# First out-projection and the first turned rows of the mixing stage moved into the last attention group, with the entry of the mixing loop written out

### What is the reference?

```python
x = x + attn_a(layernorm(x))     # 16 heads of 16; itself residual + softmax(q k / 4) v @ w_out + b_out
x = x + layernorm(x) @ (ternary(w) * scale)          # "ffn"
x = x + attn_b(layernorm(x))     # projections, causal convolutions, per-token gradients of a small memory, gate
x = x + layernorm(x) @ (ternary(w) * scale)
```

### What does the change do?

The sums of the first three batches are inverted in two halves on VectorE, behind the maxima of group 14, and the heads of chunks 0 and 1 are loaded in group 14. In the last 24 pairs of the last group TensorE gets one unit of mixing work each: eight matmuls of the out-projection of chunk 0 in pairs 8 to 15, two units of four transposes in pairs 24 and 25. VectorE adds, takes statistics, normalises and writes the turned rows and their remainders; SyncE loads the heads of chunk 2 and GpSimd divides them. The loop of `mix` begins at iteration -1, what is left of the three iterations before it is written out, and GpSimd's ten memsets of memory states move from the entry to iteration 0. `rows_1` holds the buffers that both blocks use.

```diff
@@ -157,7 +157,7 @@
             sems.append(nc.alloc_semaphore("p1_" + name))
             return sems[-1]
-        hT, hT_lo = sb("hT", [P, 2, CH, CHUNK]), [sb(f"hT_lo{i}", [P, CH, CHUNK]) for i in range(2)]
+        hT, hT_lo = sb("hT", [P, 2, CH, CHUNK]), [rows_1["zT"], rows_1["zT_lo"]]
         wq = v_all[:, NG // 2:NG // 2 + 3].rearrange("p g k c -> p (g k c)").rearrange("p (g n) -> p g n", g=CH)
...
@@ -551,6 +551,10 @@
         o_taken, o_out = sem("o_taken"), [sem(f"o_stored{i}") for i in range(QC)]
         own, bias_added = sem("vector_steps"), sem("out_bias_added")
+        z = v_st[(NG - 3) % SLOTS][:].rearrange("p k g d -> p (k g d)").rearrange("p (i c) -> p i c", c=C)
+        out_ready, x1_ready, own_rows, passed, var_ready, dev_steps, rstd_ready, z_ready, z_turned, zT_ready = map(sem, (
+            "out_in_psum", "x1", "row_steps", "passed", "variance", "deviation_steps", "rstd", "z", "zT_in_psum", "zT"))
+
         early = slice(0, B - 1)
         sums, per_head = sb("sums", [2 * H * (B - 1), CHUNK]), 2
...
@@ -580,16 +584,19 @@
                 if not first:
                     store(g - 1, 1)
                 place_max(g, u, 1)
-                if last:
-                    sp.wait_ge(inverted, 1)
+                if inverses:
+                    sp.wait_ge(inverted, 2)
                     sp.dma_start(inverses_of(inverse, early, per_head), sums[:]).then_inc(inverse_out, 16)
                     sp.wait_ge(inverse_out, 16)
                     load_heads(sp, oT, inverse, heads, 0)
                     load_heads(sp, oT, inverse, heads, 1)
-                store(g, 0)
                 if not last:
+                    store(g, 0)
                     place_max(g + 1, (u + 1) % SLOTS, 0)
                 else:
+                    sp.wait_ge(out_ready, 2)
+                    load_heads(sp, oT, inverse, heads, 2)
+                    store(g, 0)
                     store(g, 1)
             place_max(0, 0, 0)
@@ -603,7 +610,7 @@
...
@@ -630,6 +637,9 @@
             pool.tensor_tensor(rows[:, ROW_GB:ROW_GB + 1], rows[:, ROW_GB:ROW_GB + 1], norm_g, ALU.mult).then_inc(bias_added, 1)
             divide_heads(pool, heads, 0)
             divide_heads(pool, heads, 1)
+            pool.wait_ge(var_ready, 1)
+            inverse_deviation(pool, Steps(pool, dev_steps), rows_1["mv"][:, 0, 0, :, 1], const, rows_1["tmp"][:, 0, 0], rows_1["rstd"][:, 0, 0], rstd_ready)
+            divide_heads(pool, heads, 2)
             pool.wait_ge(bias_added, NCH + 2)
             pool.wait_ge(heads["divided"], 2)
@@ -690,14 +700,39 @@
             for g in range(2):
                 maxima(g + 1, 0)
                 maxima(g + 1, 1)
+            def invert(k):
+                dve.wait_ge(sums_in, 16)
+                at = slice(k * CHUNK // 2, (k + 1) * CHUNK // 2)
+                dve.reciprocal(sums[:, at], sums[:, at]).then_inc(inverted, 1)
+
             for it in range(1, 5):
                 for u in range(3):
-                    maxima(3 * it + u, 0)
-                    maxima(3 * it + u, 1)
+                    for qc in range(QC):
+                        maxima(3 * it + u, qc)
+                        if 3 * it + u == NG - 2:
+                            invert(qc)
             maxima(NG - 1, 0)
             maxima(NG - 1, 1)
-            dve.wait_ge(sums_in, 16)
-            dve.reciprocal(sums[:], sums[:]).then_inc(inverted, 1)
+
+            def add_out(n):
+                for k in range(2):
+                    dve.wait_ge(out_ready, 2 * n + k + 1)
+                    x_k = x_all[:, TPC * n + 2 * k:TPC * n + 2 * k + 2]
+                    ins = dve.tensor_tensor(x_k, x_k, ps_m[:, n, k].rearrange("p (i c) -> p i c", c=C), ALU.add)
+                    ins.then_inc(x1_ready, 1)
+                dve.wait_ge(x1_ready, 2 * n + 2)
+                moments(dve, row_steps, x_all[:, TPC * n:TPC * n + TPC], rows_1["stats"][:, n, 0], rows_1["mv"][:, n, 0], var_ready, passed)
+
+            row_steps = Steps(dve, own_rows)
+            dve.wait_ge(bias_added, NCH)
+            add_out(0)
+            dve.wait_ge(rstd_ready, 1)
+            normalise(dve, x_all[:, 0:TPC], rows_1["mv"][:, 0, 0], rows_1["rstd"][:, 0, 0], z, z_ready)
+            dve.wait_ge(z_turned, 1)
+            scale, zT, zT_lo = const["ternary_scale"][:], rows_1["zT"], rows_1["zT_lo"]
+            dve.tensor_scalar(r32(zT[:]), ps_m[:, 0], scale, None, ALU.mult).then_inc(zT_ready, 1)
+            dve.wait_ge(zT_ready, 1)
+            dve.scalar_tensor_tensor(out=r32(zT_lo[:]), in0=ps_m[:, 0], scalar=scale, in1=zT[:], op0=ALU.mult, op1=ALU.subtract)
         @block.tensor
         def _(pe):
@@ -756,6 +791,26 @@
                     for i in range(2):
                         score_for_max(*to, i0 + 2 * pair + i)
+            def begin_mixing(unit):
+
+                if unit == 0:
+                    pe.wait_ge(m_taken, M_MMS // 2 * QC * NG)
+                    pe.wait_ge(heads["divided"], 1)
+                i, c = divmod(unit, CH)
+                if i < TPC:
+                    ins = pe.matmul(ps_m[:, 0, i // 2, i % 2 * C:(i % 2 + 1) * C], heads["o"][0][:, c, i * P:(i + 1) * P], const["w_out"][:, c],
+                                    start=c == 0, stop=c == CH - 1)
+                    if i % 2 and c == CH - 1:
+                        ins.then_inc(out_ready, 1)
+                elif 0 <= unit - Z_TURN < CH:
+                    pe.wait_ge(z_ready, 1)
+                    for j in range(TPC):
+                        ins = pe.transpose(ps_m[:, 0, c, j * P:(j + 1) * P], z[:, j, c * P:(c + 1) * P], const["ident"][:])
+                    if c == CH - 1:
+                        ins.then_inc(z_turned, 1)
+
+            OUT_BEGIN, Z_TURN = KT, 2 * KT
+
             def group(g, u, last=False, first=False):
                 nxt = (u + 1) % SLOTS
                 for qc in range(QC):
@@ -766,6 +821,8 @@
                             score(g, u, qc, kt, 2 * pair)
                             score(g, u, qc, kt, 2 * pair + 1)
                             scores_ahead(g, u, qc, kt, pair, last)
+                            if last and 2 * (KT * qc + kt) + pair >= OUT_BEGIN:
+                                begin_mixing(2 * (KT * qc + kt) + pair - OUT_BEGIN)
                             weigh_last(g, u, qc, kt, pair, first)
...
@@ -849,7 +905,7 @@
     states_zeroed, zTlo_ready, last_taken = sem("states_zeroed"), sem("zT_lo"), sem("last_columns")
     own_z, own_h, own_c, own_s, own_p, passed = map(sem, (
         "stats_z_steps", "stats_h_steps", "convolution_steps", "scan_steps", "pool_steps", "passed"))
-    ITERATIONS = range(-4, NCH)
+    ITERATIONS = range(-1, NCH)
     ZEROS = 2 * 4 + TPC + 2
     def x_of(n, lo=0, hi=TPC):
@@ -895,8 +951,9 @@
             load_heads(sp, oT, inverse, heads, n)
         sp.dma_start(late_sums[:], sums_of(oT, late, per_head)).then_inc(sums_moved, 16)
+        load(3)
         for it in ITERATIONS:
-            if it == -2:
+            if it == -1:
                 sp.wait_ge(inverted, 1)
                 sp.dma_start(inverses_of(inverse, late, per_head), late_sums[:]).then_inc(sums_moved, 16)
             if it == 1:
@@ -974,11 +1031,18 @@
             pool.wait_ge(var_ready, n + 1)
             inverse_deviation(pool, steps, mv[:, n % 2, k, :, 1], const, tmp[:, n % 2, k], rstd[:, n % 2, k], ready)
-
+        def clear_states():
+
+            pool.wait_ge(rstd_h, 3)
+            for k, tile in enumerate(states):
+                pool.memset(tile, 0.0).then_inc(states_zeroed, 1)
+                pool.wait_ge(states_zeroed, k + 1)
+
+        pool.sem_inc(rstd_z, 1)
         pool.wait_ge(zeros_set, ZEROS)
-        for k, tile in enumerate(states):
-            pool.memset(tile, 0.0).then_inc(states_zeroed, 1)
-            pool.wait_ge(states_zeroed, k + 1)
+        deviation(0, 1, var_h, rstd_h)
+        deviation(1, 0, var_z, rstd_z)
+        divide_heads(pool, heads, 3)
         for it in ITERATIONS:
             if valid(it + 3):
                 deviation(it + 3, 0, var_z, rstd_z)
@@ -988,6 +1052,8 @@
                 divide_heads(pool, heads, it + 5)
             if valid(it + 2):
                 deviation(it + 2, 1, var_h, rstd_h)
+            if it == 0:
+                clear_states()
             if valid(it) and it < NCH - 1:
                 memory_terms(pool, it)
@@ -1084,6 +1150,8 @@
             act.activation(hT[n % 2][:], ps_t[:], ACT.Copy).then_inc(hT_ready, 1)
         act.wait_ge(zeros_set, ZEROS)
+        copy_hT(0)
+        copy_zT(1)
         for it in ITERATIONS:
             if valid(it + 1):
                 project_copies(it + 1)
@@ -1190,9 +1258,18 @@
             dve.scalar_tensor_tensor(out=r32(zT_lo[:]), in0=ps_t[:], scalar=const["ternary_scale"][:], in1=zT[n % 2][:],
                                      op0=ALU.mult, op1=ALU.subtract).then_inc(zTlo_ready, 1)
+
+        dve.sem_inc(x1_ready, 2)
+        for sem_z in (var_z, z_ready, zT_ready, zTlo_ready):
```

(56 more changed lines are left out.)

### What did one profiled run look like?

One profiled execution on the slowest core, in us unless ns is written; L12 is line 12 of the kernel. 1 busy time (PEld: TensorE's weight loads), 2 busy tenths in 40 slices (PEclk: granted clock), 3 DMA queues, 4 the chain that ended last, 5 costly groups with the idle time before them and its releaser, 6 DMA issues. The chain is left out here.

```text
span 1157.8 us, 22154 instructions
## 1 busy us (share of the span) xinstructions
PE 1065.8 (92%) x8566; PEld 586.2 (51%) x8566; DVE 1000.0 (86%) x1467; ACT 809.4 (70%) x1655; POOL 244.0 (21%) x345
## 2 busy tenths in 40 slices
PE   5997799999999999999999999995799998999995
PEld 4885233333333333333333333334567765888984
DVE  7877999999999999999999999915499998569887
ACT  4462288888888888888888888880468686343443
POOL 6514300000000000000000000014234334565643
PEclk9997599999999999999999999997899997799998
DMA  7694404413431441343144230023134325634321
GB/s 270 159 338 162 55 13 75 67 33 54 67 57 31 75 67 33 54 67 60 27 75 67 41 54 12 20 91 95 37 111 141 116 79 166 191 84 133 102 74 54
DMA packets 87332, 101.55 MB, mean 88 GB/s; under 512 B 21884, under 2 KB 57212, under 8 KB 87228
## 3 DMA queue, kind: packets, MB, share of 16 engines
q1 hardware_dynamic: 86396, 98.56, 35.3%
q10 hardware_dynamic: 832, 1.58, 0.4%
HBM read 55.09 MB, written 43.88 MB: 85 GB/s over the span
## 5 line engine op out<-in xcount | busy, mean ns | idle before, releaser
L653 ACT ACTIVATE prob<-ps_s 128x512 f32<-128x512 f32 x1024 | 555.7, 597 | 115.1 <-PE ps_s L723 97.7
L674 DVE TENSOR_REDUCE maxes<-ps_m 128x2 f32<-128x1024 f32 x512 | 606.6, 1218 | 17.8 <-PE ps_m L712 14.6
L735 PE MATMUL ps_o<-prob,v_ones 128*32 128x256 f32 x4096 | 327.8, 392 | 7.8 <-issue 6.7
L723 PE MATMUL ps_s<-q_stack,k_stack 64*128 64x512 f32 x1024 | 261.0, 499 | 0.0
L712 PE MATMUL ps_m<-k_stack,q_stack 62*128 62x512 f32 x1024 | 219.2, 422 | 14.7 <-DVE maxes L674 11.0
L723 PEld LDWEIGHTS ps_s<-q_stack,k_stack 64*128 64x128 f32 x1024 | 99.7, 184 | 211.3 <-ACT prob L653 186.7
L735 PEld LDWEIGHTS ps_o<-prob,v_ones 128*32 128x32 f32 x4096 | 81.6, 108 | 191.6 <-issue 100.8
L615 POOL COPY v_ones<-v_all 128x512 f32<-128x512 f32 x16 | 9.8, 614 | 531.1 <-PE ps_o L735 531.1
L712 PEld LDWEIGHTS ps_m<-k_stack,q_stack 62*128 62x128 f32 x1024 | 101.0, 192 | 31.6 <-DVE maxes L674 23.5
L69 DVE BATCH_NORM_STATS2 p_stats<-x_all 128x6 f32<-128x256 f32 x124 | 43.5, 413 | 6.7 <-DMA x_all<-in_x_dram 5.9
L1138 DVE TENSOR_TENSOR x_all<-x_all,p_a 128x512 f32<-128x512 f32 x16 | 10.9, 681 | 42.9 <-POOL p_pre_q L971 30.5
(11 more groups left out here) (276 smaller groups left out, 1497.0 us busy)
## 6 DMA issues: line engine op xcount, KB each, us to landing
qk_parts<-p_parts SPq DMA_DIRECT2D x32, 512.0 KB, 7.1
q_stack<-qk_parts SPq DMA_DIRECT2D x96, 128.0 KB, 4.7
k_stack<-qk_parts SPq DMA_DIRECT2D x96, 128.0 KB, 7.8
oT<-o_sb SPq DMA_DIRECT2D x32, 256.0 KB, 3.9
x_all<-in_x_dram SPq DMA_DIRECT2D x8, 512.0 KB, 10.2
heads<-oT SPq DMA_DIRECT2D x16, 256.0 KB
inverse<-inverse_sums SPq DMA_DIRECT2D x16, 256.0 KB
out_dram<-x_all SPq DMA_DIRECT2D x7, 512.0 KB, 3.4
```

The source lines that it names most:

```text
L653: act.activation(prob[at % P_RING][:, h], ps_s[:, (GH * at + h) % S_RING], ACT.Exp, scale=HD ** -0.5).then_inc(exp_done, 1)
L674: dve.tensor_reduce(maxes[:, i // 2, i % 2], ps_m[:, i % M_PAIRS], AX.X, ALU.max).then_inc(m_taken, 1)
L723: pe.matmul(ps_s[:, (GH * (UNITS * slot + KT * qc + kt) + h) % S_RING], r32(k_st[slot][rows, pair, kt * P:(kt + 1) * P]), r32(q_st[slot][r ...
L735: ins = pe.matmul(ps_o[32 * h:32 * h + 32, queries], v_st[slot][:, kt, h], prob[(UNITS * slot + KT * qc + kt) % P_RING][:, h, queries], st ...
```

### How fast was the old version?

| | before |
|---|---|
| median of three runs | 1158.42 us |
| profiled execution: its time, its span | 1160.27 us, 1157.8 us |
| busy over the span: PE, DVE, ACT, POOL | 92%, 86%, 70%, 21% |
| the `mix` block's first instruction | 783.6 us |
| add of half a chunk to `x_all` (L1138, DVE, mean) | 0.681 us |
| statistics of one tile of a chunk (L69, DVE, mean; four to a chunk) | 0.413 us |

### Did it help?

The edit hardly moved the run time (-0.37%).

The changed kernel takes 1155.38 us, the median of six runs (1153.38 to 1156.69), beside 1159.5 us for the kernel before in the same rounds (1157.77 to 1160.91). The ratio is 0.9963, with a 95% interval of 0.9949 to 0.9977. The forecast was 1143 us. The profiled execution took 1156.36 us, with a span of 1154.3 us.

What follows compares the result with a forecast made beforehand. Bound: TensorE and VectorE in attention, ScalarE in its last 24 pairs, a serial chain behind it. Gain 20 - 3 - 1 = 16 us, less a little for GpSimd: 1143 us, range 1138.5 to 1149.

Steps and rivals of the forecast that it cites:

- The entry: Start of mixing behind attention: the serial chain to chunk 0's projections shrinks from 38.0 us to some 18, 20 us less.
- the ternary products of chunk 0: In the mixing chain: work that stays before the first projections, put at 2.5 us.
- the 7.3 us transfer in the old chain: In the old mixing chain: read as a wait of 7.3 us for the heads of chunk 2, which the change removes.
- The units in the last group: Last 24 pairs of attention: some 0.2 us of TensorE per unit, 0.5 for four transposes, about 1 us more.
- a pair's slack beside ScalarE: Last group of attention: a pair has about 0.2 us of TensorE time to spare beside ScalarE.
- The reciprocals under the maxima: Group 14 of attention: nearly all of the 3.31 us reciprocal, now in two halves, moves the end, 3.0 us.
- VectorE is full: Attention while maxima are taken: VectorE busy 9.84 of 10 us, so nearly all the added reciprocal time moves the end.
- From there both kernels are in the same state: From the first projections on: TensorE above nine tenths busy in both kernels, so what is gained stays gained.
- GpSimd's memsets in iteration 0: Iteration 0 of mixing: GpSimd now has 5.3 us of memsets there, for which a little is taken off the gain.

### Why was the prediction wrong?

The direction was right and the size was four times too large: 16 us forecast, 4 measured. The main cause of the measured outcome: the entry of mixing became 18.25 us shorter, and 14.1 us of that were paid back in three places, 5.2 us before the last maxima, 5.4 in the last 24 pairs of attention and 3.55 in iteration -1 of mixing. The prediction had 3, 1 and nothing for these.

- **The entry.** I said that the mixing block would reach its first projections 18 us after its start instead of 38. It took 19.56 us instead of 37.81. This term held, within 2 us; most of what is missing is the ternary products of chunk 0, put at 2.5 us, which took 3.8 us: behind a wait of 3.6 us TensorE ran at its lower clock, 0.63 us for two recorded matmuls instead of 0.40. One reading under the term was wrong and did no harm to its size by luck: I took the 7.3 us transfer in the old chain for the heads of chunk 2. It brings those of chunk 3 (issued from 801.12 us; chunk 2's from 789.07), and what held the chain was GpSimd's division of them, which stood ahead of the deviation of chunk 0's hidden rows. In the changed kernel that deviation (from 806.8 us) comes ahead of the division (812.8), as the code has it, and this link is gone.
- **The units in the last group: the largest single error.** I put a unit of one matmul of the out-projection at 0.2 us of TensorE, the four transposes at 0.5, and a pair's slack beside ScalarE at 0.2, so 1 us in all. The last 24 pairs took 36.74 us instead of 31.35, 5.4 more. The step that failed is the cost of a unit: a matmul took 0.63 us between the scores and the weighing, and the slack was 0.12 (a pair took 1.12 us, of which TensorE needed 1.00). A pair with such a unit took 1.63 us, TensorE became its limit and ScalarE waited about half a microsecond in each; eight such pairs make 4.1 us and the two with transposes 1.1. Most of the error is the reading of rows with x16: the program's eight fp32 matmuls are recorded as sixteen instructions, so one matmul is two of them (eight in 3.46 us back to back at the full clock, 0.43 each). The remaining 0.2 us of a unit appears only where it stands alone between other work; why was not isolated. With six of the eight matmuls and six of the eight transposes left out, the same stretch took 33.01 us and the kernel 1151.79 us. The Trainium skill's page "FP8 and Floating Point Precision", section "TensorE Precision Notes", says that true FP32 takes four passes through the array; the trace agrees, since an fp32r matmul of the same shape starts every 0.118 us, 3.7 times as often.
- **The reciprocals under the maxima.** I said that the 3.3 us would move the end by 3.0, since VectorE was full. The stretch to the last maxima grew by 5.2 us. That each reciprocal stops TensorE was right: with one column inverted in place of 256 the stretch was 60.94 us, against 60.64 before the change and 65.84 with it. The term lacked two things. The first stop cost 1.6 us; behind the second, where TensorE had also stood 1.44 us, it ran at the lower of its clocks (granted clock 0.79 in the 8 us behind it), and that half group became 3.1 us longer. And a small VectorE operation took 0.72 us instead of 0.19 beside GpSimd's division of heads, which the change had moved into this stretch. "VectorE is full" was also too simple: the same 512 columns in eight pieces of 0.54 us made the way to the last maxima 0.6 us longer in all, in a run in which no small operation met a division. What seems to count is a stop longer than two buffers of scores can bridge; only these two lengths were tried.
- **"From there both kernels are in the same state."** They were not. Iteration -1 took 23.35 us instead of 19.80. The reciprocal of the last batch's sums had run one iteration ahead of the load of chunk 4's heads, done at 800.3 us where that load went out at 821.6; with the iterations written out it came at 817.5 us, behind a wait for turned rows, and the load of chunk 4's heads, which SyncE issues behind it and which had been free at 814.3, started at 818.9. GpSimd's division of them then held the deviation of chunk 1's hidden rows. Of the 3.55 us some 2.1 are the later transposes of these rows and 1.5 the lower clock at which TensorE did them and the out-projection behind them. With this one reciprocal moved ahead of that wait the iteration took 19.80 us again and the kernel 1152.73 us.
- **The missing 12 us** are the sum of these three, 5.2 - 3.0 = 2.2, 5.4 - 1.0 = 4.4 and 3.6 us, 10.2 in all; the entry was 1.7 short. (The stretch before group 14, 1.2 us longer, and the end, 0.6 shorter, make the profile's 12.5.) With reciprocals of one column, thinned units and the late reciprocal moved, all at once, the way from group 14 to the second projections shrank from 145.5 us to 133.4, and the kernel took 1145.95 us. That the way is then 16.2 us shorter than before the change is not the forecast come true: work for which the forecast had charged 4 us is left out there.
- **GpSimd's memsets in iteration 0**, for which I allowed a little: the rest of the span from iteration 0 on was 0.6 us shorter than before. This stretch varied from 313.5 to 317.7 us among the eight profiles, so a cost of a microsecond or two would not be seen.

What stays open: the changed kernel and its six variants reached group 14 between 692.4 and 695.0 us in their profiles, the kernel before at 691.6 in its one profile. In the projection stage a group of matmuls came every 1.38 us instead of 1.36. Whether that is where the shared buffers lie, or chance, was not tried. Nor is it shown how often a division of GpSimd meets a vulnerable VectorE operation; in the four profiles with full divisions and full reciprocals it cost from nothing (0.19 us) to 2.1 us, which may be part of why runs of one kernel differ by several microseconds.

### What carries over to other kernels?

Work put into a stage that an engine paces is free only up to that engine's slack per step, and the slack has to be set against the cost of the program's operation, not of one recorded instruction: count the instructions in a row against the operations in the code first. Where one engine feeds another through two buffers, put extra work in pieces shorter than the buffers bridge; here one stop of 1.7 us cost 1.6 to 3.1, and the same work in four pieces of 0.54 us about 0.3. When a pipeline's first iterations are written out, follow every rare instruction that was tied to an iteration number, for what was far ahead of its reader may now stand right in front of it.

### What did the runs show of the hardware that was not expected?

TensorE fell to the lower clock (1.2 GHz) in the middle of a dense stretch, after a stand of 1.44 us in the changed kernel and of 1.93 us in the one with the reciprocals in eight pieces; the first stop of the same kind, also 1.44 us at 696.4 us, left the clock at 1.00. A stop's price here was 1.6 or 3.1 us. This is not scatter: in all three profiles with two whole reciprocals (the changed kernel, the one with thinned units, the one with the late reciprocal moved) the first stop left the clock at 1.00 and the second brought it to 0.79 over the window of 8 us from 718, and the two half groups took 21.8 and 23.3 us. What sets the second stop apart is not shown.

In the kernel with the reciprocals in eight pieces a VectorE operation on 16 columns with both tensor inputs in SBUF took 2.28 us instead of 0.18 while GpSimd multiplied heads (733.97 to 736.34 us), and ended with it. The same happened, shorter, in two other profiles (0.72 and 1.05 us). The Trainium skill's page "SBUF — State Buffer", section "SBUF: two separate sides", describes a port pair shared by VectorE and GpSimd as an exclusive lock, held for a whole instruction, that a VectorE operation with two SBUF inputs needs against a GpSimd operation that reads SBUF. The trace agrees: the operation was issued 0.12 us after GpSimd's started and was held 2.1 us, and in the four profiles in which no such operation met a division none took over 0.19 us.
